# Counts for two memory heads taken by 16-bit integers in the token layout, with their table units spread over the round

**Profiler page.** One profiled execution on the slowest core, in us unless ns is written; L12 is line 12 of the kernel. 1 busy time (PEld: TensorE's weight loads), 2 busy tenths in 40 slices (PEclk: granted clock), 3 DMA queues, 4 the chain that ended last, 5 costly groups with the idle time before them and its releaser, 6 DMA issues.

```text
span 16184.1 us, 279816 instructions
## 1 busy us (share of the span) xinstructions
PE 10829.1 (67%) x67106; PEld 8344.5 (52%) x67874; DVE 11807.8 (73%) x53533; ACT 9044.6 (56%) x25210; POOL 12208.5 (75%) x12420
## 2 busy tenths in 40 slices
PE   4666666766666666766666666666766666666666
PEld 3455555555455555555555555555555455455554
DVE  6777777777777777777777777777777777777775
ACT  3555555555555555555555555555555555555554
POOL 5777777777777777777777777777777777777776
PEclk8777777777777777777777777777777777777776
DMA  2222222222222222222222222222222222222222
GB/s 54 52 52 52 53 53 52 52 53 53 53 52 53 53 53 52 52 53 53 53 52 53 53 53 52 53 52 53 52 53 53 53 52 53 53 53 52 52 53 45
DMA packets 422131, 848.60 MB, mean 52 GB/s; under 512 B 217152, under 2 KB 219328, under 8 KB 420032
## 3 DMA queue, kind: packets, MB, share of 16 engines
q0 software_dynamic: 399360, 816.06, 23.1%
q1 hardware_dynamic: 20928, 11.72, 0.3%
HBM read 822.79 MB, written 4.19 MB: 51 GB/s over the span
## 4 chain that ended last, share of the span: by engine, by line
POOL 75%; issue 24%; DVE 0%; PE 0%; POOLq 0%; ACT 0%; DMA 0%; DVEq 0%; ACTq 0%; SPq 0%
POOL kv L511 74%; POOL feat L495 1%; DVEq L1067 0%; POOLq L509 0%; DMA params_sb<-params 0%; DVE newton L1084 0%; POOLq L409 0%; POOLq L520 0%; DVE rstd L1086 0%; DVE picked L1286 0%; ACT kv L722 0%; DMA feat<-feature_table,feat_idx 0%; POOLq L503 0%; PE bank L832 0%; PE bank L872 0%
## 5 line engine op out<-in xcount | busy, mean ns | idle before, releaser
L511 POOL DMA_INDIRECT kv<-memory_table,rows x12288 | 12087.1, 984 | 3804.6 <-issue 3744.3
L722 ACT ACTIVATE kv<-kv,weight 128x128 f32<-128x128 f32 x12288 | 3836.2, 396 | 906.5 <-DMA kv<-memory_table,rows 906.5
L1036 PE MATMUL bank<-table,wgt 128*128 128x128 f32 x16384 | 2356.1, 291 | 0.1
L1036 PEld LDWEIGHTS bank<-table,wgt 128*128 128x128 f32 x16384 | 2180.3, 206 | 39.5
L977 PE MATMUL bank<-idx_b,sel_rank 16*128 16x512 bf16 x1024 | 576.4, 563 | 2414.5 <-DVE hot L1341 2263.4
L702 ACT ACTIVATE wgt<-bank 128x512 f32<-128x512 f32 x2048 | 1222.6, 597 | 1324.3 <-PE bank L1005 877.3
L531 ACT ACTIVATE cnt_rep<-bank 128x256 f32<-128x256 f32 x1024 | 392.4, 383 | 2806.2 <-PE bank L978 2806.1
L689 ACT ACTIVATE short<-bank,short_col 128x512 bf16<-128x512 f32 x2048 | 1404.4, 686 | 269.7 <-PE bank L993 269.7
L977 PEld LDWEIGHTS bank<-idx_b,sel_rank 16*128 16x128 bf16 x1024 | 100.2, 98 | 2707.8 <-issue 2692.6
L1001 PE MATMUL bank<-s_hi,sel 128*128 128x256 bf16 x4096 | 1183.0, 289 | 45.1 <-ACT wgt L702 44.8
L1001 PE MATMUL bank<-s_lo,sel 128*128 128x256 bf16 x4096 | 1186.6, 290 | 0.0
(11 more groups left out here) (290 smaller groups left out, 23767.6 us busy)
## 6 DMA issues: line engine op xcount, KB each, us to landing
kv<-memory_table,rows POOLq DMA_INDIRECT x12288
out<-h SPq DMA_DIRECT2D x128, 32.0 KB
feat<-feature_table,feat_idx POOLq DMA_INDIRECT x128, 3.3
params_sb<-params SPq DMA_DIRECT2D x1, 1901.0 KB, 9.7
kv<-params SPq DMA_DIRECT2D x1, 1280.0 KB, 5.6
tok_i<-tokens SPq DMA_DIRECT2D x1, 64.0 KB, 9.4
table<-memory_table SPq DMA_DIRECT2D x1, 0.5 KB, 23.2
```

Source lines behind the costliest of these rows:

```text
L511: pool.indirect_dma_start(kv[:, h, t, :], None, memory_table, bass.IndirectOffsetOnAxis(rows[k][:, h, t:t + 1], 0)).then_inc(kv_landed[h], 16)
L722: ins = nc.scalar.activation(kv[:, h, t, :], kv[:, h, t, :], ACT.Copy, scale=weight[k][:, h, t:t + 1])
L1036: ins = mm(ps_acc[:, h * T:(h + 1) * T], wgt[u % 2][:, j, h, :], table[:, h, c, :], start=(c == 0 and h == 0), stop=(c == CHUNKS - 1), ski ...
```

**Timings so far.**

| | value |
|---|---|
| median time | 16,184.06 us |
| time of the profiled execution / its span | 16,184.06 us / 16,184.1 us |
| GpSimd busy | 12,208.5 us, 75% |
| VectorE busy | 11,807.8 us, 73% |
| TensorE matmul busy | 10,829.1 us, 67% |
| ScalarE busy | 9,044.6 us, 56% |
| chain that ended last | GpSimd 75%, issue 24% |
| GpSimd's idle time that waits for rows from VectorE, in all | 60.3 us |
| rank-pair matmul, before the stair | 576.4 us busy, 1,024 of 563 ns |
| comparison into hot with the counts | 492.9 us busy, 1,024 of 481 ns |

**Task.**

```python
def _pk(x, Wq_pk, pk_keys):                                   # HEADS 8, NUM_KEYS 64, top 16
    q = (x @ Wq_pk).reshape(b, n, 2, HEADS, DIM_KEY).transpose(2, 0, 1, 3, 4)
    sim = jnp.einsum('pbnhd,pkhd->pbnhk', q, pk_keys)
    scores, idx = jax.lax.top_k(sim, 16)
    idx0 = idx[0]
    idx1 = idx[1] * NUM_KEYS
    index = (idx0[..., :, None] + idx1[..., None, :]).reshape(b, n, HEADS, 256)
    score = (scores[0][..., :, None] + scores[1][..., None, :]).reshape(b, n, HEADS, 256)
    final_scores, pk_idx = jax.lax.top_k(score, 16)
    return softmax(final_scores), jnp.take_along_axis(index, pk_idx, axis=-1)

kv_scores, indices = _pk(x, Wq_pk, pk_keys)
ind = indices + offsets[None, None, :, None]
k = jnp.einsum('bnhk,bnhkd->bnhd', kv_scores, keys_table[ind])
v = jnp.einsum('bnhk,bnhkd->bnhd', kv_scores, values_table[ind])
```

**Modification.** The eight rank pairs go. VectorE computes the stair where tokens are partitions: for each side it packs 32 times the key index plus the count (or the remaining rank) into a 16-bit integer, subtracts 32 times every key number, and takes the minimum over the 16 ranks as unsigned integers by halving (16, 8, 4, 2, 1). A result under 32 is the count. The scratch tiles lie in `picked` and `scores2`. TensorE turns the finished stair with two matmuls against the identity. The 16 units begin at tick 14 with a step of 4.4 ticks, where they began at tick 35 with a step of 3. The split of the scores into three parts and the work of the units are as before, and so are the gathers.

```diff
-UNIT_TICK = 35
-PER_UNIT = 3
+UNIT_TICK = 14
+PER_UNIT = 4.4
...
+        half = DENSE * KEYS * TOP
+        spare16 = picked[:, :, :, :].rearrange("p h k c -> p (h k c)").bitcast(I16)
+        gaps = spare16[:, 0:half].rearrange("p (h i r) -> p h i r", h=DENSE, i=KEYS)
+        best8 = spare16[:, half:half + half // 2].rearrange("p (h i r) -> p h i r", h=DENSE, i=KEYS)
+        low16 = scores2[:, :, :].rearrange("p g k -> p (g k)").bitcast(U16)
...
-                for c in range(RANK_PAIRS):
-                    yield RANK_TICK + RANK_COPY + RANK_TICKS * c
...
-                    act.wait_ge(rank_ready, count)
-                    copy(cnt_rep[c % 2][:, :], ps_d[:, 0:DT]).then_inc(cnt_taken, 1)
...
-                        mm(ps_s[:, 0:2 * DT], pick, idx_b[:, :], start=True, stop=True)
-                        mm(ps_d[:, 0:DT], pick, cnt_b[:, :], start=True, stop=True).then_inc(rank_ready, 1)
...
-                            ins = mm(ps_acc[:, 0:DT], to_key[:, side, :], hot[(c - 1) % 2][:, side, :],
-                                     start=(c == 1 and side == 0), stop=(c == RANK_PAIRS and side == 1))
...
+                yield 98
+                V.scalar_tensor_tensor(marks[:, 0, :, :], top_f[:, GATHERED:HEADS, :], float(KEY_STEP), partners_n[:, :, :],
+                                       ALU.mult, ALU.add)
+                V.scalar_tensor_tensor(marks[:, 1, :, :], top_f[:, HEADS + GATHERED:GROUPS, :], float(KEY_STEP),
+                                       par("ranks_left").rearrange("p (h r) -> p h r", h=DENSE), ALU.mult, ALU.add)
+                done()
+                shape = [T, DENSE, KEYS, TOP]
+                for side in range(2):
+                    V.tensor_tensor(gaps, marks[:, side, :, :].unsqueeze(2).to_broadcast(shape),
+                                    key_steps[:, :, :].unsqueeze(1).to_broadcast(shape), ALU.subtract)
+                    done()
+                    V.tensor_tensor(best8.bitcast(U16), gaps[:, :, :, 0:8].bitcast(U16), gaps[:, :, :, 8:16].bitcast(U16), ALU.min)
+                    done()
+                    yield 101 + 3 * side
+                    V.tensor_tensor(best4[side], best8[:, :, :, 0:4].bitcast(U16), best8[:, :, :, 4:8].bitcast(U16), ALU.min)
+                done()
+                both4 = low16[:, 0:2 * quarter].rearrange("p (s i r) -> p s i r", s=2 * DENSE, i=KEYS)
+                V.tensor_tensor(best2, both4[:, :, :, 0:2], both4[:, :, :, 2:4], ALU.min)
+                done()
+                V.tensor_tensor(best1, best2[:, :, :, 0], best2[:, :, :, 1], ALU.min)
+                done()
+                by_side = best1.rearrange("p (s h) i -> p s h i", s=2)
+                for side in range(2):
+                    ins = V.scalar_tensor_tensor(stair_tok[:, :, side, :], by_side[:, side, :, :], float(KEY_STEP),
+                                                 by_side[:, side, :, :], ALU.is_lt, ALU.mult)
                 ins.then_inc(dense_in_ready, 1)
...
-                    V.scalar_tensor_tensor(hot[c % 2][:, 0, :], ps_s[:, 0:DT], par("iota_key"), cnt_rep[c % 2][:, :],
-                                           ALU.is_equal, ALU.mult)
-                    V.tensor_scalar(hot[c % 2][:, 1, :], ps_s[:, DT:2 * DT], par("iota_key"),
-                                    par("rank_weight")[:, c:c + 1], ALU.is_equal, ALU.mult).then_inc(hot_ready, 1)
```

More of the change, by code:

```diff
@@ L24 @@
 U32 = mybir.dt.uint32
+I16 = mybir.dt.int16
+U16 = mybir.dt.uint16
 BF16 = mybir.dt.bfloat16
@@ L39 @@
 BY_VECTOR = [h for h in range(GATHERED) if h not in BY_TENSOR]
-UNIT = 512 // (DENSE * T)
-UNITS = CHUNKS // UNIT
-RANK_PAIRS = TOP // 2
+SLOTS = 4
+UNITS = CHUNKS * DENSE // SLOTS
 MIXER_PACE = 2.4
@@ L48 @@
 SELECT_START = 0
-RANK_TICK = 12
-RANK_COPY = -0.02
-RANK_COMPARE = 1.25
 SCALE_TICK = 14.31
@@ L58 @@
 AFTER_PACE = 1.88
-RANK_TICKS = 2.64
-UNIT_TICK = 35
-PER_UNIT = 3
+UNIT_TICK = 14
+PER_UNIT = 4.4
 AFTER_WEIGHTS = 3
@@ L64 @@
 DKEY = D // 2
-PICK_HEADS = GATHERED // 2
+PICK_HEADS = (GATHERED + 1) // 2
 CAND = [TOP // (i + 1) for i in range(TOP)]
@@ L78, with strips @@
 LOG1P_TERMS = 8
+KEY_STEP = 32
+def strips(u):
+    at, out = u * SLOTS, []
+    while at < (u + 1) * SLOTS:
+        c, h = divmod(at, DENSE)
+        heads = min(DENSE - h, (u + 1) * SLOTS - at)
+        out.append((c, h, heads, (at - u * SLOTS) * T))
+        at += heads
+    return out
 def param_layout():
@@ L84, in param_layout @@
         ("ident", T, T), ("causal", T, T), ("cand_base", NCAND, T), ("head_offset", GATHERED * TOP, T),
-        ("iota_expert", EXPERTS, T), ("ones_row", T, 1), ("iota_key", 1, 128), ("rank_weight", RANK_PAIRS, 128),
+        ("iota_expert", EXPERTS, T), ("ones_row", T, 1), ("iota_key", KEYS, T), ("ranks_left", DENSE * TOP, T),
         ("w_ig", 128, 128), ("b_ig", 1, 128), ("w_visit", D, VISIT), ("b_visit", 1, D),
@@ L204, in build_program @@
         einv = [sb(f"einv{k}", [T, HEADS]) for k in range(2)]
-        idx_raw = sb("idx_raw", [T, 2, DENSE, TOP])
         weight = [sb(f"weight{k}", [T, GATHERED, TOP]) for k in range(2)]
@@ L211, in build_program @@
         sel = sb("sel", [128, KEYS, KEYS], BF16)
-        sel_rank = sb("sel_rank", [TOP, TOP, KEYS], BF16)
-        to_key = sb("to_key", [128, 2, 128], BF16)
+        ident_b = sb("ident_b", [128, 128], BF16)
+        key_steps = sb("key_steps", [T, KEYS, TOP], I16)
+        marks = sb("marks", [T, 2, DENSE, TOP], I16)
         cand3 = sb("cand3", [T, DENSE, NCAND])
@@ L217, in build_program @@
         sd = sb("sd", [T, DENSE, 128])
-        idx_b = sb("idx_b", [TOP, 2 * DT], BF16)
-        cnt_b = sb("cnt_b", [TOP, DT], BF16)
+        stair_tok = sb("stair_tok", [T, DENSE, 2, KEYS], BF16)
         s_hi = sb("s_hi", [128, DT], BF16)
@@ L223, in build_program @@
         s_r1 = sb("s_r1", [128, DT])
-        s_r2 = sb("s_r2", [128, DT])
-        cnt_rep = [sb(f"cnt_rep{k}", [128, DT]) for k in range(2)]
-        hot = [sb(f"hot{k}", [128, 2, DT], BF16) for k in range(2)]
         stair = sb("stair", [128, DT], BF16)
-        short = sb("short", [128, UNIT * DT], BF16)
+        short = sb("short", [128, SLOTS * T], BF16)
         push_down = sb("push_down", [128, 128], BF16)
         short_col = sb("short_col", [128, 1])
-        wgt = [sb(f"wgt{k}", [128, UNIT, DENSE, T]) for k in range(2)]
+        wgt = [sb(f"wgt{k}", [128, SLOTS, T]) for k in range(2)]
+        half = DENSE * KEYS * TOP
[3 more added lines that the diff above has]
+        low16 = scores2[:, :, :].rearrange("p g k -> p (g k)").bitcast(U16)
+        quarter = half // 4
+        best4 = [low16[:, s * quarter:(s + 1) * quarter].rearrange("p (h i r) -> p h i r", h=DENSE, i=KEYS) for s in range(2)]
+        best2 = spare16[:, 0:quarter].bitcast(U16).rearrange("p (s h i r) -> p (s h) i r", s=2, h=DENSE, i=KEYS)
+        best1 = spare16[:, quarter:quarter + quarter // 2].bitcast(U16).rearrange("p (s h i) -> p (s h) i", s=2, h=DENSE)
         kk = sb("kk", [T, HEADS, D])
@@ L337, in build_program @@
         selectors_ready = sem("selectors_ready")
+        scores_used = sem("scores_used")
         dense_in_ready = sem("dense_in_ready")
@@ L341, in build_program @@
         split_ready = sem("split_ready")
[L342 to L346, removed]
         unit_ready = sem("unit_ready")
@@ L585, in select @@
                     act.wait_ge(params_landed, 16)
-                    act.wait_ge(dense_in_ready, count)
+                    act.wait_ge(scores_used, count)
                 for s in range(2):
@@ L673, in dense @@
                 act.wait_ge(denseT_ready, n)
-                copy(idx_b[:, :], ps_s[0:TOP, 0:2 * DT])
-                copy(cnt_b[:, :], ps_d[0:TOP, 0:DT])
-                copy(s_hi[:, :], ps_d[:, 256:256 + DT]).then_inc(denseT_taken, 1)
-                for c in range(RANK_PAIRS):
-                    yield RANK_TICK + RANK_COPY + RANK_TICKS * c
-                    count = value(act, (n - 1) * RANK_PAIRS + c + 1)
-                    act.wait_ge(params_landed, 16)
-                    act.wait_ge(rank_ready, count)
-                    copy(cnt_rep[c % 2][:, :], ps_d[:, 0:DT]).then_inc(cnt_taken, 1)
[L683 to L686, removed]
+                copy(s_hi[:, :], ps_d[:, 0:DT])
+                copy(stair[:, :], ps_s[:, 0:DT]).then_inc(denseT_taken, 1)
                 def fall_short(u):
@@ L701, in dense @@
                     act.wait_ge(unit_ready, count)
-                    nc.scalar.activation(wgt[u % 2][:, :, :, :].rearrange("p c h t -> p (c h t)"), ps_s[:, :], ACT.Exp).then_inc(wgt_ready, 1)
+                    nc.scalar.activation(wgt[u % 2][:, :, :].rearrange("p c t -> p (c t)"), ps_s[:, :], ACT.Exp).then_inc(wgt_ready, 1)
                     if u < UNITS - 1:
@@ L956, in dense @@
                 pe.wait_ge(dense_in_ready, n)
[L957 to L960, removed]
                 for h in range(DENSE):
-                    nc.tensor.transpose(ps_d[0:TOP, h * T:(h + 1) * T], partners_n[:, h, :], ident)
```

(73 more changed lines are left out.)

**Predicted.** The prediction took GpSimd's 12,288 gathers to bound the kernel. 16,184 us plus 282 us of stretch (2.2 us for each of 128 sequences) gave about 16,460 us, range 16,320 to 16,700 us, slower 0.91.

**Effect.** Change in run time: +0.28%.

The kernel takes 16,226.91 us (16,222.95 to 16,233.13) where it took 16,182.62 us in the same comparison: 1.0028 times as long, with a 95% interval of 1.0018 to 1.0038. The change makes it 44 us, or 0.28%, slower.

What follows compares the result with a forecast made beforehand.

Steps and rivals of the forecast that it cites:

- GpSimd is the bound, and what the change takes from the others shows nowhere: Whole kernel: gathers fill 12,087 of 16,184 us; removing replication, comparison and scatter on PSUM, TensorE and ScalarE gains nothing.
- The new operations stretch gathers: VectorE beside GpSimd: added operations with two SBUF inputs, 7,936 elements per sequence, hold gathers back, adding 282 us.
- Their length, 4.4 us per sequence by bytes: New VectorE operations: 7,936 elements take 8.8 us at picked's 1.11 ns each; half the bytes gives 4.4 us, taken.
- Half of that length lost to gathers: New VectorE operations: long ones lost about 80%, short ones about half; half of 4.4 is 2.2 us a sequence, 282 us.
- the 536 us taken for their stretch: Gathers before the change: at 0.94 us each, 11,551 us; 536 us are stretch, about 2.1 us per subtraction into picked.
- The short one's half: Short VectorE operations: a 0.47 us one stretched its neighbouring gather to 1.18 us, read as about half its time lost.
- The old stretch as it was: Subtractions into picked: 536 us of stretch in the kernel before; the sum had no term for any change in it.
- The strongest rival, that the short operations fall between the gathers' accesses: New VectorE operations: they miss the gathers' accesses, or 16-bit ones hold nothing, giving 16,190 us; within 0.2% had 0.06.

**Why the prediction was right in its direction and wrong in its size.**

In this part, the stretch is what a gather takes beyond the 0.94 us of one left alone, and an operation's phase is the time from the last gather's start to its own.

The main cause of the 44 us is that the new operations of VectorE, which read two SBUF tensors each, stretch GpSimd's gathers, but only where they are running as a gather starts. That costs 73 us; the old subtractions into picked stretch gathers by 35 us less than before, and other operations by 10 us more. With the two subtractions into gaps and the minima by halving left out, and all else of the change kept, the kernel took 16,180 us, within 0.1% of the kernel before.

- **GpSimd is the bound, and what the change takes from the others shows nowhere: right.** The change takes 851 us of busy time from TensorE and 369 us from ScalarE, and the time shows none of it. The span less the gathers' busy time is 4,097.0 us before and 4,098.2 us after.
- **The new operations stretch gathers: right.** They account for 73 us of stretch, and leaving the subtractions and minima out took 47 us off the time.
- **Their length, 4.4 us per sequence by bytes: nearly.** The subtractions and minima take 5.5 us, and the last comparison, which had no term in the sum, another 0.5 us; the largest takes 1.22 us for 2,048 elements, and with its marks in 32 bits 2.29 us. The Trainium skill, "VectorE: DVE Perf Modes", section "Side-by-side: where the cycles go for N=2048 bf16", has 1,224 ns with 16-bit pairs and 2,293 ns without for this size; the runs agree for 16-bit integers, at 1,221 and 2,290 ns.
- **Half of that length lost to gathers: wrong, and this is the step that failed.** The loss was 73 us over 128 sequences, 0.57 us each, a tenth of their length; 2.2 us, or 282 us in all, were forecast. The share was scaled from operations of other lengths, and both readings behind it were off. The long ones, the 2.66 us subtractions into picked, lost 465.6 us or 1.82 us each, 68% of their length and not 80%: part of the 536 us taken for their stretch is that a gather left alone takes 0.944 us and not 0.94. They are also longer than a gather's 1.25 us cycle and can't avoid a start; a 1.22 us one can. The short one's half was read from a gather that started at 8048.25 and took 1.18 us, and from an operation of 0.47 us beside it. That operation began 0.44 us after the gather's start. What ran before it, in the trace of the kernel before, was

```profile
8048.18 0.18 DVE L1265 TENSOR_TENSOR cand_i<-top_f 128x36 f32<-128x36 f32 x1
...
8048.29 0.21 DVE L1265 TENSOR_TENSOR cand<-top_s 128x64 f32<-128x64 f32 x1
8048.42 0.19 DVE L1265 TENSOR_TENSOR cand_i<-top_f 128x48 f32<-128x48 f32 x1
```

These follow each other without a gap until 48.61, and with the end of such a run the rule (stretch = end − gather's start − 0.12 us) gives the 0.24 us measured. So no row gave a share for short operations. For a phase spread evenly over the cycle, the rule gives one: an operation of d us holds a gather that starts between 0.05 us after its start and 0.12 us before its end, which makes an estimate of (d − 0.17)² / 2.5 us for d under 1.25. That is 0.44 us for 1.22 us, 0.11 for 0.69 and 0.03 for 0.42, about 1.2 us a sequence or 155 us for all the new ones. The other 80 us or so were saved by phase: 106 of the 128 second subtractions start 0.19 to 0.27 us after a gather's start and end about when the next one starts. Shifting that subtraction 0.75 us later, by a one-input operation put before it, raised the time to 16,348 us; a longer one, which shifted it by about a full cycle, brought 16,263 us.

- **The old stretch as it was: wrong, and left out of the sum.** The subtractions into picked, with the same 2.66 us, stretch gathers by 35 us less after the change. The first of each round gives 40 us of that and the second takes 5 back. The first begins sooner after a gather's start, on average at 0.26 us where it was 0.58 us, and each 0.1 us of that is 0.1 us of stretch by the rule. In six further kernels, each the changed one with one edit, these subtractions stretch gathers by 442 to 474 us in all. With the dense units put back to their old places the time was 16,323 us, all of the difference being stretch.
- **The strongest rival, that the short operations fall between the gathers' accesses**, was true for most of their length. Its other half, that 16-bit ones don't hold gathers at all, was false: a 16-bit subtraction of 1.22 us stretched a gather to 1.59 us. The first half should have been a term of the sum, and not an exception with a small chance.

That the time went up, as forecast, follows from the mechanism; that it went up by no more than 44 us owes much to phases that nobody chose.

What stays open is why the changed kernel's phases are as good as they are. They follow from the order of all pieces on VectorE, and every edit tried raised the stretch by the subtractions into picked, by 12 to 43 us.

**What to carry to other kernels.**

Where GpSimd issues gathers without a pause, price a VectorE operation with two SBUF inputs by its length against the gathers' cycle: well above the cycle all of its further length is paid (1.09 us of stretch for 1.07 us of length, when the 1.22 us subtractions were made 2.29 us long), and below it the cost falls, by the estimate above with about the square of the length, and depends on where it starts. Keep such operations under one cycle, or give them one input (a reduction) or a PSUM input: in the trace before, 526 gathers started while a two-input operation of over 0.4 us with one input in PSUM had at least 0.15 us left to run, and none was stretched; 2,083 started so beside a reduction, and 3 were stretched, by 0.02 us at most. A change of some tenths of a per cent in such a kernel can be phase alone: compare the stretch by operation before crediting the code that moved.

**What the runs showed of the hardware that was not expected.**

With the second subtraction shifted 0.75 us later, it ended at 8079.99 and held a gather that took 1.59 us from 8079.22. The held gather went on as the operation ended, and the next start came 1.12 us after that end, at 8081.11. So operations right behind are nearly free: the 0.69 us minimum that followed at 8080.07 ran between two starts. One long hold therefore protects those that follow it.

The gathers don't hold VectorE back in turn. The 256 subtractions into gaps took 1.212 to 1.226 us each, although a gather was running in some part of every one.

The Trainium skill, "SBUF — State Buffer", section "Who interferes with whom", says that a VectorE instruction with two SBUF inputs contends with a GpSimd instruction that reads SBUF. The trace agrees: a gather beside a 2.66 us subtraction takes 2.86 us. A one-input reduction of 1.21 us, running as a gather started at 8031.07, left it at 0.94 us.
